# Relation block of a four-block transformer: scores, bias sums and row maxima half a batch ahead of the exponentials

### Which function is being tuned?

```python
def _L1_xattn_ref(query, key, value, mask, Wq, bq, Wk, bk, Wv, bv, Wo, bo, rel_emb):
    ...                                   # 16 heads of width 8, S = 128
    scores = jnp.einsum('bhqd,bhkd->bhqk', Q, K) / jnp.sqrt(jnp.float32(dk))
    bias = rel_emb[rel].transpose(2, 0, 1)
    scores = scores + bias[None]
    scores = jnp.where(mask == 0, -jnp.inf, scores)
    weights = jax.nn.softmax(scores, axis=-1)
    weights = jnp.nan_to_num(weights, nan=0.0)
    context = jnp.einsum('bhqk,bhkd->bqhd', weights, V) ...
    return context @ Wo.T + bo
...
x = x + jnp.tanh(g_xattn[1]) * _L1_xattn_ref(_layernorm(x), ctx_1024, ctx_1024, mask, ...)
x = x + jnp.tanh(g_ffn[1]) * _L1_ffn_ref(_layernorm(x), ...)   # 8 experts, top 2
```

### Which lines change?

Scores, bias sums and maxima of groups 2 and 3 are made at the start of a batch, and those of groups 0 and 1 of the next batch in its middle (`half`). The maxima get four places of four columns each, in `sums`, instead of two in `nmx`, so `top` waits for the exponentials of four groups earlier and not of two. VectorE's other duties stand in two groups behind the two halves. On TensorE `job_s` of the second half of a batch moves from group 1 to the front of group 0, ahead of `job_t` and the projection; `job_s` of the next batch's first half moves from the front of group 3 to group 2, behind `job_t`. ScalarE's order is unchanged.

```diff
--- before.py
+++ after.py
@@ -866,7 +866,7 @@
                         evict_oc(b - 1)
                     act.wait_ge(st.s_mx, b * 4 + (g + 1))
                     for j in range(4):
-                        last = nc.scalar.activation(P4[g][:, j, :], P4[g][:, j, :], ACT.Exp, bias=nmx[:, g % 2, j:j + 1])
+                        last = nc.scalar.activation(P4[g][:, j, :], P4[g][:, j, :], ACT.Exp, bias=sums[:, g, j:j + 1])
                     last.then_inc(st.s_exp, 1)
                     if not (known == 0 and g == 0):
                         evict_t(b, g - 1)
@@ -941,8 +941,15 @@
             def top(b, g):
                 u = b * 4 + g
                 dve.wait_ge(st.s_add, u + 1)
-                wait(dve, st.s_exp, u - 1)
-                V_.tensor_reduce(nmx[:, g % 2, :], P4[g][:], AX.X, ALU.max, negate=True).then_inc(st.s_mx, 1)
+                wait(dve, st.s_exp, u - 3)
+                V_.tensor_reduce(sums[:, g, :], P4[g][:], AX.X, ALU.max, negate=True).then_inc(st.s_mx, 1)
+
+            def half(b, g):
+
+                for i in range(2):
+                    add(b, g + i)
+                for i in range(2):
+                    top(b, g + i)
 
             def evict_o(n):
 
@@ -988,41 +995,41 @@
                 first = known == 0
                 one, two, three = (known is None or known + n <= LAST for n in (1, 2, 3))
                 m_stats, m_score, m_choose, m_place = route_steps(par, known, it)
-                for g in range(4):
-                    if g % 2 == 0:
-                        add(b, g)
-                        add(b, g + 1)
-                    top(b, g)
-                    if g == 0 and known not in (0, 1):
-                        evict_ot(b - 2)
-                    if g == 1 and known not in (0, 1):
-                        evict_y(b - 2)
-                    if g == 2 and one:
-                        evict_v(1 - par, st.job_of_v(b + 1))
-                    if g == 3 and not first:
-                        evict_o(b - 1)
-                    if g == 3 and two:
-                        evict_h(par, st.job_of_h(b + 2))
-                    if g == 0 and two:
-                        norm(b + 2, par)
-                    if g == 1 and three:
-                        stats(b + 3, 1 - par)
-                    if m_stats is not None and g in (1, 2):
-                        route_stats(dve, m_stats, g - 1)
-                    if m_score is not None and g == 0:
-                        route_norm(dve, m_score)
-                    if m_score is not None and g == 2:
-                        route_evict(dve, m_score)
-                    if m_choose is not None and g == 0:
-                        route_choose(dve, m_choose)
-                    if m_place is not None and g == 0:
-                        route_count(dve, m_place)
-                    if m_place is not None and g == 1:
-                        route_slots(dve, m_place)
-                    if m_score is not None and g == 3:
-                        route_scores(dve, m_score)
+                half(b, 2)
+                if known not in (0, 1):
+                    evict_ot(b - 2)
+                if two:
+                    norm(b + 2, par)
+                if m_score is not None:
+                    route_norm(dve, m_score)
+                if m_place is not None:
+                    route_count(dve, m_place)
+                if known not in (0, 1):
+                    evict_y(b - 2)
+                if three:
+                    stats(b + 3, 1 - par)
+                if one:
+                    evict_v(1 - par, st.job_of_v(b + 1))
+                if m_choose is not None:
+                    route_choose(dve, m_choose)
+                if one:
+                    half(b + 1, 0)
+                if m_score is not None:
+                    route_evict(dve, m_score)
+                if not first:
+                    evict_o(b - 1)
+                if two:
+                    evict_h(par, st.job_of_h(b + 2))
+                if m_stats is not None:
+                    for j in range(2):
+                        route_stats(dve, m_stats, j)
+                if m_place is not None:
+                    route_slots(dve, m_place)
+                if m_score is not None:
+                    route_scores(dve, m_score)
 
             def run():
+                half(0, 0)
                 over_batches(dve, body, 2, 3)
                 evict_ot(LAST - 1)
                 route_norm(dve, 6)
@@ -1137,12 +1144,12 @@
                 one, two = (known is None or known + n <= LAST for n in (1, 2))
                 _, m_score, m_choose, m_place = route_steps(par, known, it)
                 for g in range(4):
-                    if g == 1:
+                    if g == 0:
                         job_s(b, 1, par)
-                    elif g == 3 and one:
-                        job_s(b + 1, 0, 1 - par)
                     if not (first and g == 0):
                         job_t(b, g - 1)
+                    if g == 2 and one:
+                        job_s(b + 1, 0, 1 - par)
                     if g == 0 and known not in (0, 1):
                         job_ot(b - 2)
                     if g == 1 and known not in (0, 1):
```

### What did one profiled run look like?

One profiled execution on the slowest core, in us unless ns is written; L12 is line 12 of the kernel. 1 busy time (PEld: TensorE's weight loads), 2 busy tenths in 40 slices (PEclk: granted clock), 3 DMA queues, 4 the chain that ended last, 5 costly groups with the idle time before them and its releaser, 6 DMA issues.

```text
span 761.3 us, 15505 instructions
## 1 busy us (share of the span) xinstructions
PE 630.1 (83%) x4588; PEld 479.8 (63%) x4588; DVE 529.0 (69%) x1608; ACT 467.4 (61%) x1363; POOL 227.9 (30%) x336
## 2 busy tenths in 40 slices
PE   1668999999999999989899999788787878763760
PEld 1446778888888888877567767455465646452640
DVE  5486888888888888685467787668877787751210
ACT  2467777777777777553377775687675667710210
POOL 3142111111111100033256552222434333323453
PEclk9988999999999999998799999999998898955895
DMA  8335433333333334330560000000000000022121
GB/s 260 118 87 101 98 84 94 83 90 82 90 76 93 74 87 88 73 77 9 198 152 0 0 0 4 9 6 8 12 16 21 18 7 11 6 57 57 15 24 17
DMA packets 63474, 45.68 MB, mean 60 GB/s; under 512 B 8597, under 2 KB 57150, under 8 KB 62784
## 3 DMA queue, kind: packets, MB, share of 16 engines
q1 hardware_dynamic: 59712, 42.40, 22.0%
q0 software_dynamic: 3712, 2.66, 2.6%
HBM read 15.62 MB, written 5.32 MB: 28 GB/s over the span
## 4 chain that ended last, share of the span: by engine, by line
PE 49%; DVE 22%; issue 10%; ACT 9%; DMA 4%; POOL 4%; SPq 1%; DVEq 0%; ACTq 0%; POOLq 0%
PE O L1926 5%; PE D L1926 5%; PE S L659 5%; PE O L659 3%; ACT kZ L869 3%; DMA out_dram<-pad 3%; PE S L1926 3%; PE A L1926 3%; PE A L1045 3%; PE T L1974 3%; PE S L1045 3%; PE T L1088 2%; POOL out_dram L1334 2%; PE T L1926 2%; PE A L659 2%
## 5 line engine op out<-in xcount | busy, mean ns | idle before, releaser
L1646 ACT ACTIVATE Pe<-S,nmx 128x128 f32<-128x128 f32 x256 | 74.4, 395 | 69.8 <-DVE nmx L1800 69.7
L869 ACT ACTIVATE kZ<-kZ,nmx 128x128 f32<-128x128 f32 x256 | 81.8, 396 | 57.6 <-DVE nmx L945 57.6
L1926 PEld LDWEIGHTS O<-Vs,PT 128*128 128x128 f32 x512 | 67.4, 196 | 22.5 <-issue 16.4
L1926 PE MATMUL O<-Vs,PT 128*128 128x65 f32 x512 | 67.6, 276 | 12.9 <-DVE Os L1782 12.9
L1563 POOL TENSOR_TENSOR rstd<-mv,epst 128x1 f32<-128x1 f32 x16 | 7.5, 466 | 181.9 <-DVE mv L1749 181.9
L806 POOL TENSOR_TENSOR pad<-rowM,hm_rel 128x512 f32<-128x512 f32 x32 | 33.0, 1052 | 95.5 <-ACT rowM L840 78.8
L1864 DVE SCALAR_TENSOR_TENSOR Pe<-G,Pe 128x512 f32<-128x512 f32 x64 | 44.1, 689 | 9.8 <-ACT Pe L1646 9.7
L1800 DVE TENSOR_REDUCE nmx<-S 128x4 f32<-128x512 f32 x64 | 42.6, 682 | 10.8 <-PE S L1926 10.8
L1926 PE MATMUL A<-hTs,WqT 128*128 128x128 f32 x256 | 44.1, 298 | 6.3 <-DVE kZ L1770 5.5
L1974 PEld LDWEIGHTS T<-ident,Pe 128*128 128x128 f32 x256 | 28.5, 145 | 32.2 <-issue 22.0
L1974 PE MATMUL T<-ident,Pe 128*128 128x128 f32 x256 | 43.3, 294 | 5.7 <-DVE Pe L1864 5.7
(11 more groups left out here) (256 smaller groups left out, 1730.6 us busy)
## 6 DMA issues: line engine op xcount, KB each, us to landing
pad<-pad SPq DMA_DIRECT2D x128, 64.0 KB, 2.0
G<-Gc SPq DMA_DIRECT2D x128, 64.0 KB
G<-pad SPq DMA_DIRECT2D x128, 64.0 KB
ctxS<-ctxT_dram SPq DMA_DIRECT2D x32, 64.0 KB, 2.3
slot_rows<-blank SPq DMA_DIRECT2D x1, 1048.0 KB, 8.5
pad<-slot_rows SPq DMA_DIRECT2D x8, 131.0 KB, 2.5
pad<-rel_bias_dram SPq DMA_DIRECT2D x1, 1024.0 KB, 4.8
pad<-mask_dram SPq DMA_DIRECT2D x1, 1024.0 KB, 6.9
```

What stands on the lines that cost most here:

```text
L869: last = nc.scalar.activation(P4[g][:, j, :], P4[g][:, j, :], ACT.Exp, bias=nmx[:, g % 2, j:j + 1])
L1646: last = nc.scalar.activation(Pe[g % 2][:, j, :], bS[g % 2][:, 128 * j:128 * j + 128], ACT.Exp, bias=nmx[:, g % 2, j:j + 1])
L1926: return M(o, l, r, start=start, stop=stop)
```

### What were the times without the change?

| what | value |
|---|---|
| three runs | 764.85, 761.11, 762.62 us; median 762.62 |
| profiled execution | 763.15 us, its span 761.3 us, granted TensorE clock 0.916 of full speed |
| whole span, busy | PE 83%, DVE 69%, ACT 61%, POOL 30% |
| 490 to 500 us, no routing yet: busy of 10 us | PE 8.57, DVE 6.72, ACT 8.36, POOL 2.73 |
| 610 to 620 us, with routing: busy of 10 us | PE 7.78, DVE 9.13, ACT 7.09, POOL 3.69 |
| exponentials of one group of four heads, ACT (L869) | 1.28 us |
| copy of one transposed group, ACT (L851) | 0.57 us |
| queries and keys out of PSUM, ACT (L835, L840) | 0.62 us each |
| projection of queries and keys, PE (L1045 A), from 607.18 us | 1.51 us |
| transposes of one group, PE (L1088) | 0.66 us |

### What was expected?

No engine was taken as full: ScalarE would pace unrouted batches, a closed loop across engines routed ones. Savings of 3 us (four batches) and 8 us (twelve), together 11 of 762.6, gave 751.5 us, range 741 to 763.

### Faster or slower?

The kernel now needs 3.1% more time.

The changed kernel takes 777.47 us (median of four runs, 774.96 to 785.07) against 763.55 us (four runs, 761.11 to 764.85): 13.9 us more, 1.8% by the medians. The ratio reported with these times is 1.031, 95% interval 1.0238 to 1.0382, and the eight times do not bear it out: only the slowest run of the one over the fastest of the other would give 1.031. Ratios here leave out runs more than 1.5% above the fastest of their kernel. The profiled execution took 775.06 us, its span is 773.3 us.

What follows compares the result with a forecast made beforehand.

Steps and rivals of the forecast that it cites:

- the waits for maxima: ScalarE in the relation block: most of its 51.3 us idle for VectorE's maxima goes, maxima being ready half a batch early.
- the idle time: Relation block: the large idle sum shrinks mainly into waits for the projection and for VectorE.
- Without routing: Four batches without routing: ScalarE sets the pace, 11 us a batch becomes about 10.2, 3 us less in all.
- a new loop: Routed batches: closed chain from a half's maxima through evictions, prefix sums, scores, transposes, projection and keys to the next maxima, 11.2 us.
- its length, 11.9 us: Routed batch: chain of 11.2 us, near 11.9 with hand-overs between engines, against 12.6 before; 8 us less in twelve batches.
- The logits: TensorE, routed batches: would wait behind the half's sums and maxima on VectorE, holding up scores, transposes and projection; no separate size.
- The prefix sums: TensorE, routed batches: 0.4 us of the 11.2 us chain, together with output and hidden evictions of 0.9.
- only half, 0.6 us: Routed batches, after the key spreading: half the next scores, 0.6 us, before two sums and two maxima of 2.7.
- All TensorE terms: TensorE's part of the routed chain: prefix sums 0.4, scores 1.1, transposes 0.7, projection 1.5, half the next scores 0.6 us.
- The risk: Routed batches: hand-overs of 1.8 us rather than 0.7 make 13 us a batch, 766.5 us; slower by over 0.5% had chance 0.13.

Runs made afterwards that it cites:

- the run without the loop: Changed kernel with scatter behind next keys, logits' copy ahead of the half, prefix sums behind the projection, routing scores read out of PSUM sooner: 741.82 us, ratio 0.9775.
- the early copy alone: Changed kernel with only the copy of the transposed routing rows for the logits moved ahead of the half on VectorE: 766.62 us, ratio 1.0053.

### Why was the prediction wrong?

Forecast were 751.5 us and a gain of 1.5%; measured are 777.47 us against 763.55 us, 13.9 us or 1.8% more than the kernel before, above the range of 741 to 763 us.

**The main cause.** The change closes a chain from one half batch to the next through duties of the expert routing, and this chain is longer than the batch was. VectorE makes a half's sums and maxima ahead of the copies and evictions that the routing's logits and prefix sums wait for; on TensorE these stand ahead of the next scores, transposes and projection; from the projection come the keys, which GpSimd spreads only after a row scatter whose slots are also computed behind the half; and the keys give the scores that the next half waits for. With scores, sums and maxima left where the change puts them, and only routing duties moved off this chain (scatter behind the keys, the logits' copy ahead of the half, prefix sums behind the projection, routing scores read out sooner), the kernel took 741.82 us, a ratio of 0.9775 to the kernel before. A pair of routed batches took 26.2 us before the change, 30.2 us after it and 22.2 us in that run. The kernel before was not run with the routing duties moved in the same way, so the 2.2% are not the worth of the change alone; that the chain makes the loss rests on the chain of the profile and on the runs below, in which its links were taken out one after the other.

**Right: the waits for maxima go.** They fell from 51.3 to 2.3 us. But the idle time was said to shrink mainly into waits for the projection and for VectorE; ScalarE's new waits are 67.3 us, and 49.1 of them are for transposes. Without routing a batch was said to go from 11 to 10.2 us; it went from 10.3 to 9.4 us. The gain of 0.8 us was nearly right (measured 1.0), with both levels 0.7 to 0.8 us too high.

**Right in kind: a new loop sets the pace with routing.** It was named with nearly all its members, and it is the chain of the profile.

**Wrong: its length, 11.9 us.** This is the step that turned the sign. Measured are 14.0 us in the batch with the logits and 16.95 us in the one with the prefix sums, and 14.9 us a batch over the ten with routing (12.6 us before). Five terms were missing or too small:

- The row scatter on GpSimd was left out of the sum. Before the change it was off the path: it ended 5.0 us ahead of the next keys (578.77 and 583.77 us). The last step of its slots began 3.2 us after the keys before it (572.95 and 569.80), and begins 8.2 us after them now (581.03 and 572.82), since the slots moved behind the half together with VectorE's other duties, and now keys that are ready at 584.4 us start at 586.85: 2.4 us a pair. With the scatter issued behind the keys, and nothing else changed, the kernel took 768.50 us, ratio 1.0111; with the slots computed ahead of the half instead, 771.23 us, ratio 1.0126.
- The logits were named as a risk but not put into the sum. Their copy takes 0.34 us of the chain and they 0.6 us, and TensorE stands idle 8.8 us for them in six batches. With the copy moved ahead of the half as well as the scatter behind the keys, the kernel took 763.69 us, ratio 1.0019.
- The prefix sums were priced at 0.4 us. At the upper level of the clock they take 1.18 us, and in the kernel before they took 1.25 to 1.44 us.
- Of the scores that the next half waits for only half, 0.6 us, was charged. The first sum began 1.25 us after their start (576.28 for 575.03), and 2.19 us after it at the lower clock (591.23 for 589.04).
- All TensorE terms were priced at the full clock. While TensorE waits 2.8 us for late keys the granted clock falls to 0.50, and in the batch after it scores take 2.12 and 2.01 us for 1.17 and 1.06, prefix sums 2.30 us for 1.18 (their time in the run without the loop), transposes 1.04 for 0.59, the projection 2.32 for 1.35: 4.4 us of the 16.95. The kernel before was not free of this either (a projection of 2.25 us from 593.82 us), so a sum at the full clock was set against a measured 12.6 us that held some of it. The Trainium skill (TensorE: Matmul & The Clock Gate, section "HAM oscillation — how this bites in real kernels") describes a kernel whose matmuls start slow anew behind each wait between bursts; this trace agrees for the wait for the keys, with 2.79 us idle and 0.50 behind it. Not every wait did it: behind the 1.49 us idle ahead of the logits at 579.14 us the clock stayed at 1.00.

**The risk was the right one, and too cheap.** The way to end slower was said to be logits and prefix sums behind the half, at 13 us a batch and 766.5 us. The routed batches took 15.1 us on average in three pairs, and 13.1 us before the change. That sum also took off 1 us for the stretch without routing, where the forecast took off 3; with 3 it gives 764.5 us. What was not foreseen is that the parts meet: in the trace a late key, the wait of TensorE for it, the lower clock and a projection at that clock follow each other into the next, later keys. With the late scatter TensorE's waits for keys fell from 12.4 to 6.5 us and the time at the lower clock from 48 to 35 us; that one makes the other is a reading, as no run held the clock fixed. The parts don't add either. Of the 4.0 us by which a pair of batches had grown, the late scatter alone gives back 2.7 us, the early copy alone 2.5, and both together 3.7 (one profiled execution each).

**A rival that fell.** The scores that now stand ahead of the transposes on TensorE do not cause the loss: with the transposes first the four runs took 771.58 to 784.81 us, where 760 us or less would have borne this out. In one of the two slower of them ScalarE waited 23.0 us for transposes in the second bank for 39.0, and 41.6 us for the projection for 18.2.

Open: how the loss divides between plain waits and the lower clock. The clock is at its lower level for 48 us of the stretch after the change and 30 us before it, but no run held the clock fixed. Open too is the size of the gain without the chain: the late prefix sums and the early routing scores were run only together.

### What carries over to other kernels?

When work is moved earlier on one engine, write down everything that now stands behind it, on that engine and on each engine that waits for it, and follow the chain until it closes; sum a whole round of it, queues of side duties included (a scatter that ends 5 us early today is on the path once its input comes 5 us later). Duties of another stage that only share an engine or a PSUM bank belong behind the step that feeds the next round: here the kernel with the same main change took 777.47 us with them in the chain and 741.82 us with them out of it (before the change 763.55 and 760.81 us beside them). And price TensorE's terms at the clock that the new waits will leave it.

### What was not expected of the hardware?

- A wait of 2.8 us of TensorE is followed by very different low stretches. With 2.79 us idle the clock was low from about 588.5 to 602 us, 13.6 us; with 2.80 us idle, in the kernel with the early copy, from about 585.7 to 592.5 us, 6.8 us. With the late scatter it fell at about 595 us although the last idle time, ahead of the prefix sums, was 1.70 us. Why the stretches differ is not settled.
- An indirect row scatter holds GpSimd for 0.97 us and 0.30 us more pass before the next starts (585.88 behind 584.60); four of them kept the engine from 581.99 to 586.85 us, with the keys waiting from 584.4 us. The Trainium skill (GPSIMD Engine Reference, section "4. When to use GPSIMD") says that a DMA issued there has its descriptors made by two of that engine's cores. The rows agree in that the engine is busy in that time; which cores work no run here shows.
- With the closed chain gone the clock stayed at 1.00 from 484 to 636 us, where the kernel before the change had low stretches from about 574, 592, 602 and 629 us. From 636 to 670 us, past the last keys, it was low for most of the time, so the sum at the lower level from 482 to 670 us is 31 us there against 30 us in the kernel before.
